# Attention over a paged cache: the cached keys split a step ahead, and the first head's queries rounded apart

### What does this kernel compute?

```python
q = rope(rmsnorm(x @ Wq.T, q_norm_w), pos)          # 32 heads of 128
k = rope(rmsnorm(x @ Wk.T, k_norm_w), pos)          # 8 heads of 128
v = x @ Wv.T
k_all = concat([k_cache[block_table], k])           # 512 cached + 128 new keys
v_all = concat([v_cache[block_table], v])
scores = einsum('bqhd,bkhd->bhqk', q, repeat(k_all, 4)) * SCALE
probs = softmax(where(valid, scores, -1e30))
o = einsum('bhqk,bkhd->bqhd', probs, repeat(v_all, 4))
x = x + o.reshape(b, s, 32 * 128) @ Wo.T
```

### What does the change do?

`kH` and `kL` become two buffers each. The high part of the cached keys of step m + 1 is made in the turn in which that of step m was made (`cached_keys`), at the same place in ScalarE's order; its low part (`low_keys`) stands behind the sums of the query squares in VectorE's order. Those of step 0 are made ahead of the first turn. The queries of head 0 are turned into the second bank of `scores[0]`, rounded by an instruction of their own, and their low part is made before VectorE waits for the rest.

```diff
-        kH = sbuf("kH", [P, KEYS], F32R)
-        kL = sbuf("kL", [P, KEYS], F32R)
+        kH = [sbuf(f"kH{i}", [P, KEYS], F32R) for i in range(2)]
+        kL = [sbuf(f"kL{i}", [P, KEYS], F32R) for i in range(2)]
...
+            def cached_keys(m, slot):
+
+                hold(act, act_passed, kv_in[slot], 32 * (m // 2 + 1))
+                wait(act, scored, (m - 1) * R)
+                A.copy(kH[slot][:, 0:CACHE], k_raw[slot][:, :]).then_inc(cache_hi, 1)
+
...
-                    hold(act, act_passed, kv_in[q], 32 * (m // 2 + 1))
-                    wait(act, scored, m * R)
-                    A.copy(kH[:, 0:CACHE], k_raw[q][:, :]).then_inc(cache_hi, 1)
+                    if not isinstance(m, int) or m + 1 < STEPS:
+                        cached_keys(m + 1, p)
                     act.wait_ge(k_turned, m + 1)
-                    A.copy(kH[:, CACHE:KEYS], scores[0][:, 0, 0:P]).then_inc(k_hi, 1)
+                    A.copy(kH[q][:, CACHE:KEYS], scores[0][:, 0, 0:P]).then_inc(k_hi, 1)
                     act.wait_ge(q_turned, m + 1)
-                    A.copy(qH[:, :], turned[1][:, :]).then_inc(q_hi, 1)
+                    A.copy(qH[:, 0:P], scores[0][:, 1, 0:P]).then_inc(q_hi0, 1)
+                    A.copy(qH[:, P:R * P], turned[1][:, P:R * P]).then_inc(q_hi, 1)
...
             A.activation(table_out[:, :], ident[:, 0:1], ACT.Exp).then_inc(table_in, 1)
+            cached_keys(0, 0)
             steps(act, turn)
...
+            def low_keys(m, slot):
+
+                dve.wait_ge(cache_hi, m + 1)
+                rest(kL[slot][:, 0:CACHE], k_raw[slot][:, :], kH[slot][:, 0:CACHE]).then_inc(cache_lo, 1)
...
                 if begins:
-                    dve.wait_ge(cache_hi, m + 1)
-                    rest(kL[:, 0:CACHE], k_raw[q][:, :], kH[:, 0:CACHE]).then_inc(cache_lo, 1)
                     dve.wait_ge(k_hi, m + 1)
-                    rest(kL[:, CACHE:KEYS], scores[0][:, 0, 0:P], kH[:, CACHE:KEYS]).then_inc(k_lo, 1)
+                    rest(kL[q][:, CACHE:KEYS], scores[0][:, 0, 0:P], kH[q][:, CACHE:KEYS]).then_inc(k_lo, 1)
+                    dve.wait_ge(q_hi0, m + 1)
+                    rest(qL[:, 0:P], scores[0][:, 1, 0:P], qH[:, 0:P]).then_inc(q_lo0, 1)
                     dve.wait_ge(q_hi, m + 1)
-                    rest(qL[:, 0:P], turned[1][:, 0:P], qH[:, 0:P]).then_inc(q_lo0, 1)
                     rest(qL[:, P:R * P], turned[1][:, P:R * P], qH[:, P:R * P]).then_inc(q_lo, 1)
                     dve.wait_ge(q_sq, m + 1)
                     wait(dve, q_mean_ok, m)
                     V.tensor_reduce(q_sums[:, :], p_q[:, :].rearrange("p (h d) -> p h d", h=R), AX.X, ALU.add
                                     ).then_inc(sums_ok, 1)
+                    if not isinstance(m, int) or m + 1 < STEPS:
+                        low_keys(m + 1, p)
...
             low_row(0, 0)
+            low_keys(0, 0)
             steps(dve, turn)
...
-                        last = passes(nc, scores[h % 2][:, a, 0:HALF], [(qH[:, s], qL[:, s], kH[:, k], kL[:, k])])
+                        last = passes(nc, scores[h % 2][:, a, 0:HALF], [(qH[:, s], qL[:, s], kH[p][:, k], kL[p][:, k])])
...
-                    for h in range(R):
+                    nc.tensor.transpose(scores[0][:, 1, 0:P], q_u[:, 0, :], ident[:, :])
+                    for h in range(1, R):
                         last = nc.tensor.transpose(turned[1][:, h * P:(h + 1) * P], q_u[:, h, :], ident[:, :])
                     last.then_inc(q_turned, 1)
```

More of the change, by code:

```diff
@@ L162, in attention @@
             "o_hi", "cache_hi", "q_hi", "k_hi", "table_in", "w_hi"))
-        x_hi = sem("x_hi")
+        x_hi, q_hi0 = sem("x_hi"), sem("q_hi0")
         x_lo, q_lo0 = sem("x_lo"), sem("q_lo0")
```

### Where does the old version spend its time?

One profiled execution on the slowest core, in us unless ns is written; L12 is line 12 of the kernel. 1 busy time (PEld: TensorE's weight loads), 2 busy tenths in 40 slices (PEclk: granted clock), 3 DMA queues, 4 the chain that ended last, 5 costly groups with the idle time before them and its releaser, 6 DMA issues. The chain is left out here.

```text
span 1266.7 us, 30623 instructions
## 1 busy us (share of the span) xinstructions
PE 1200.2 (95%) x6872; PEld 1035.7 (82%) x6872; DVE 983.8 (78%) x2200; ACT 796.4 (63%) x1648; POOL 841.8 (66%) x1257
## 2 busy tenths in 40 slices
PE   2777899999999999999999999999999999999978
PEld 0566688888888888888888888888888888888757
DVE  6772688888888888888888888888888888888633
ACT  5544566666666666666666666666666666666544
POOL 2242777777777777777777777777777777777511
PEclk9988999999999999999999999999999999999999
DMA  5212333223333332333333223333332233332045
GB/s 174 76 55 59 81 85 77 74 79 84 85 85 84 84 82 67 83 84 84 84 85 84 70 75 84 84 85 84 85 84 68 79 83 85 84 84 55 1 148 192
DMA packets 234854, 106.60 MB, mean 84 GB/s; under 512 B 152657, under 2 KB 218450, under 8 KB 234706
## 3 DMA queue, kind: packets, MB, share of 16 engines
q1 hardware_dynamic: 233680, 106.20, 32.2%
q10 hardware_dynamic: 1154, 0.18, 0.1%
HBM read 104.20 MB, written 35.65 MB: 110 GB/s over the span
## 5 line engine op out<-in xcount | busy, mean ns | idle before, releaser
L342 ACT ACTIVATE prob<-scores,bias,q_inv 128x640 f32<-128x640 f32 x256 | 227.1, 887 | 297.9 <-DVE bias L437 297.9
L411 DVE TENSOR_TENSOR ptL<-turned,ptH 128x512 fp32r<-128x512 f32 x320 | 220.7, 690 | 104.4 <-ACT ptH L335 101.5
L431 DVE CUSTOM_DVE_ANT_0 scores<-scores,late 128x640 f32<-128x640 f32 x256 | 211.9, 828 | 42.7 <-PE scores L61 33.7
L259 POOL TENSOR_SCALAR prob<-prob,den_inv 128x640 f32<-128x640 f32 x256 | 206.2, 806 | 15.0 <-DVE den_inv L442 12.2
L335 ACT CAST ptH<-turned 128x512 fp32r<-128x512 f32 x320 | 179.3, 582 | 25.5 <-PE turned L537 25.5
L537 PE MATMUL turned<-ident,prob 128*128 128x128 f32 x1280 | 192.0, 272 | 0.0
L537 PEld LDWEIGHTS turned<-ident,prob 128*128 128x128 f32 x1280 | 159.9, 141 | 27.2 <-DVE ptL L411 0.6
L61 PE MATMUL p_q<-wH,xH 128*128 (+1 forms) x512 | 178.0, 348 | 2.8 <-DVE xL L411 2.3
L61 PE MATMUL scores<-kH,qH 128*128 128x320 f32 x512 | 170.8, 334 | 3.7 <-ACT prob L342 2.6
L61 PE MATMUL p_q<-wH,xL 128*128 (+1 forms) x512 | 173.0, 338 | 0.0
L61 PE MATMUL p_q<-wL,xH 128*128 (+1 forms) x512 | 172.7, 337 | 0.0
(11 more groups left out here) (211 smaller groups left out, 2888.3 us busy)
## 6 DMA issues: line engine op xcount, KB each, us to landing
gathered<-in_kv_cache SPq DMA_DIRECT2D x1024, 32.0 KB, 2.1
wr<-in_wall SPq DMA_DIRECT2D x64, 320.0 KB, 3.3
k_raw<-gathered SPq DMA_DIRECT2D x64, 256.0 KB, 3.6
v_raw<-gathered SPq DMA_DIRECT2D x64, 256.0 KB, 4.1
raw_mask<-in_mask SPq DMA_DIRECT2D x8, 1024.0 KB, 5.6
xTs<-in_xT SPq DMA_DIRECT2D x2, 1024.0 KB, 11.1
out<-y SPq DMA_DIRECT2D x8, 256.0 KB, 2.1
r_raw<-in_wall SPq DMA_DIRECT2D x5, 320.0 KB, 3.1
```

Of the source, the lines that this page charges most:

```text
L259: done = Gp.tensor_scalar(prob[p][:, h, :], prob[p][:, h, :], den_inv[p][:, h:h + 1], 1.0, ALU.mult, ALU.mult)
L342: A.activation(prob[p][:, h, :].rearrange("p (a k) -> p a k", a=2), scores[h % 2][:, :, 0:HALF], ACT.Exp, bias=bias[p][:, h:h + 1], scale= ...
L411: return V.tensor_tensor(o, full, high.bitcast(FP32), ALU.subtract)
L431: V.tensor_tensor_reduce(out=s, in0=s, in1=late[:, :, :], scale=1.0, scalar=LOWEST, op0=ALU.subtract, op1=ALU.max, accum_out=row_max[:, h: ...
```

### What were the times without the change?

| what | value |
|---|---|
| median of 3 runs (lowest, highest) | 1269.32 us (1268.02, 1269.87) |
| profiled execution: its own time, span | 1268.86 us, 1266.7 us |
| TensorE matmul busy, 123 to 1190 us (attention) | 1061.15 of 1067 us |
| VectorE, ScalarE, GpSimd busy there | 880.12, 702.21, 790.91 us |
| granted TensorE clock there | 1.00 |
| subtraction ptL<-turned,ptH, 128x512, mean on VectorE | 690 ns |
| cached key subtraction, 24 of them, lowest/median/highest | 1106/1166/1227 ns |
| all waits of the SyncE queue, 400 to 800 us (24 steps) | 0.7 us, 3 times, for wL of GpSimd |
| idle time of VectorE before the second maximum at 635.10 us | 0.26 us, for the scores |

### Did it help?

Change in run time: +0.74%.

| what | before | changed |
|---|---|---|
| median of 11 runs (lowest, highest), us | 1269.22 (1267.46, 1271.26) | 1279.69 (1270.75, 1282.53) |
| ratio of the times, 95% interval | | 1.0074 [1.0055, 1.0094] |
| profiled execution: time, span, us | 1268.86, 1266.7 | 1270.75, 1268.6 |

The change made the kernel slower by 0.74%. One thing is needed to read the numbers. The times of the changed kernel lie on two levels, 1270.75 and 1272.77 us on the lower one and nine times 1277.55 to 1282.53 us on the upper one; those of the kernel before lie on one. The trace is of the lower level (1270.75 us), so it shows 1.9 us of the loss and not 10.5.

What follows compares the result with a forecast made beforehand. TensorE was taken to set the pace at about 16.94 us per step. From 1269.3 us, 3 us gained in the steps and 2.5 us lost at the start gave near 1268.8 us, range 1257 to 1282.

Steps and rivals of the forecast that it cites:

- The wait ahead of the first scores: TensorE's first score matmul starts 0.56 us after the transposes, 0.36 elsewhere; the change regains 0.2 us per step, 12 to 13 us.
- The moved subtraction delays the second head's Exp: On VectorE, behind the sums, it moves first maximum to second maximum by 0.3 to 0.6 us; fourth score pass loses 0.1 to 0.2.
- The strongest way to slower: Moved VectorE subtraction keeps 1.23 us; score pass waits 0.3 us longer than won, about 1285 us over 62 steps.
- ScalarE stands waiting for the first load: At the start, ScalarE's first K and V copy moves from 113.55 to about 116.2; TensorE needs it, 2.5 us lost once.
- The SyncE queue as a second bound: Queue waited only 0.7 us in 24 steps; cached keys needed as their load lands; net gain 0.03 to 0.07 us per step.

### Why was the prediction wrong?

The forecast was no change worth the name, 1268.8 us, with a range of 1257 to 1282 us; the median was 1279.69 us, up by 0.74% with an interval of 0.55 to 0.94%. That it lies inside the range is luck: the upper end stood there for a slow subtraction on VectorE, which did not come.

**The main cause.** Splitting the cached keys a step ahead takes away the step of slack between the page load and its use, and binds the compute engines to the SyncE queue, which issues that load. Before, the cached keys that ScalarE rounded had been loaded a step earlier, and it waited for that load once, at the start. After, it needs them in the step in which the load is issued: it waited for it ahead of 60 of 64 casts, 39.3 us in all, and from the seventh to the last but one rounded them 4.0 to 4.6 us behind the issue of a load that takes 4.0 us. Most of this wait stands where ScalarE had waited for the turned queries before (48.0 us in all, now 13.3 us), so it is a sign that no slack is left and not itself the loss. The queue issues 19 DMAs per step and takes 16.5 to 17.6 us for them, 16.9 us in the mean, as long as TensorE's step of 16.92 us. Anything by which it falls behind now stops the step. Before, falling behind by 0.1 us in each of 64 steps would have come to 6.4 us (an estimate), less than the step of slack.

The runs that show it: with only the keys split ahead the kernel took 1278.58 us, with only the queries split 1264.41 us. The kernel that has both halves and issues the page load about 3 us earlier took 1270.08 us in four runs timed beside these two, while the same move in the kernel before changed nothing (1268.18 us beside 1268.92 us). With the earlier load, the old start, and one DMA per step moved from SyncE to ScalarE, it took 1264.93 us, 14.8 us less than the changed kernel. Of these, 8.7 us (1273.61 to 1264.93) stand between the kernels without and with that last step, although the period in the trace was the same in both (16.88 us): the trace without it is of an execution of 1264.66 us, and eight of ten timed ones took 1272.65 us or more. These two kernels were timed on different chips, with the kernel before at 1268.45 and 1269.53 us beside them; that the chip plays no part in the long executions is not shown.

Executions of the changed kernel lay at 1271 to 1273 or 1277 to 1283 us; with time to spare in the queue all lay within 2.5 us. What makes an execution long stays open. The one trace of a long execution is that of the kernel with only the keys split ahead (1278.31 us). In it TensorE's period was 17.055 us, against 16.917 us before, and 61 steps of this difference come to 8.4 us, most of the 9.4 us that it took longer. The queue's own time per step, its waits taken off, was not longer there (16.9 us, as before); but between 200 and 1190 us it waited 27 times for a subtraction of GpSimd, 9.6 us in all, where it had waited 3 times before. So the queue was not slower of itself: it waited for the engines as they waited for it.

**The steps of the prediction, one by one.**

- *The wait ahead of the first scores, 0.2 us per step, is given back.* Nearly right: the distance fell from 0.546 to 0.395 us, 0.15 us per step. With the load issued 3 us earlier it fell to 0.354 us, the whole 0.2 us. But 0.065 us of it came back where the forecast had no term, between the second transposes of a step and the projection of K and V (0.353 us before, 0.418 us after); what that projection waits for the trace does not say.
- *The moved subtraction delays the second head's Exp, and the fourth score pass loses 0.1 to 0.2 us per step.* Right in kind, a little less in size: 0.52 us instead of 0.36 us in every second step, 0.087 us in the mean. With the fourth pass that makes 0.152 us lost of the 0.151 us won, so in this trace the step gained nothing. Moving the subtraction behind the first maximum took the wait at the fourth pass away, but the subtraction then took 0.95 us and TensorE waited for the probabilities instead, and the period stayed at 16.89 us.
- *The strongest way to slower, that the subtraction keeps its 1.23 us.* It did not: it took 0.68 us in all steps. The time came out slow without it. The price set on this way does not add up either: 0.3 us over 62 steps and 2.5 us at the start, on 1269.3 us, give 1290 us and not 1285 us, and both lie outside the range.
- *ScalarE stands waiting for the first load, 2.5 us lost once.* Right: the first copy of K and V came 4.13 us behind TensorE's projection and had been 1.74 us behind, 2.4 us more. In the kernel with the earlier load, putting the start back made the first scores come 2.8 us sooner after that projection.
- *The SyncE queue as a second bound, net gain 2 to 4 us.* This is the step that failed. The prediction saw that the load was now needed in the step in which it lands and that the queue had waited only 0.7 us in 24 steps, and it let this lower the gain but put no loss on it. That number was a warning: a queue that waits for nothing has nothing to spare. The term was not a cap on the gain but the largest loss, some 8 us of the 10.5 us once the 2.4 us of the start are taken off (an estimate, as the other terms cancel in the trace). Without the binding the gain is there: 1264.93 us, 4.6 us below the kernel run beside it. With it, the trace of the changed kernel, of an execution of 1270.75 us, has a period of 16.955 us, 0.04 us above before, and the median is up by 10.5 us.

**What the cached half is worth when nothing binds it: nothing that shows.** The queries split alone took 1264.41 us and a period of 16.854 us; both halves with the queue relieved took 1264.93 us and 16.882 us, on another chip. With both halves the first pass comes 0.11 us sooner behind its transposes than with the queries alone (0.36 against 0.47 us), but the projection of K and V and the fourth pass come 0.04 and 0.08 us later behind theirs.

### What carries over to other kernels?

Before work is moved a step ahead, look at what feeds it: the time from the issue of its load to its use, less the time to landing, is the slack. Here it went from a whole step to nothing. A DMA queue that shows almost no waits need not have time to spare; here it had none. Compare its time from step to step with that of the engine that sets the pace, and where the two are within a per cent, as here, keep a full step between load and use, or take issues off it. And where a change loosens one chain and tightens another, split it: here one half gained 4.5 us and the other lost twice that.

### What did the runs show of the hardware that was not expected?

Issuing DMAs costs enough to bound a kernel: sixteen gathers of 32 KB took 12.70 us of the SyncE queue's 16.70 us per step, about 0.8 us each, while the 16 DMA engines were busy for 32% of the attention.

Between 400 and 800 us the same 128x512 subtraction on VectorE took 1.11 to 1.23 us ahead of the first scores, 0.68 us behind the sums, and 0.95 us behind the x subtraction. In the steps read, GpSimd was normalising a probability tile at the same time in the first place and splitting V in the last; in the second it waited for the sums, and then worked on a tile of 128x4. That GpSimd's activity is the cause was not tested by itself.

Executions of one kernel lay on two levels some 8 us apart, at the same granted clock of about 0.99, where the page load was needed in the step of its issue and the queue had no time to spare. They lay on one level, 2.5 us wide, with time to spare in the queue, and 4.3 us wide or less in the kernels with a whole step between load and use.
